# Grouped attention: the sum of four heads' projection weights on GpSimd instead of VectorE

## What was changed

The function `weight_sum` moves from VectorE's program to GpSimd's. VectorE called it after the first of a step's three score reductions; GpSimd calls it between the low parts of the next step's query weights and the low parts of this step's projection weights. The waits and the semaphore counts are the same.

```diff
@@ in GpSimd's program
+            def weight_sum(n):
+                pool.wait_ge(p_in, 16 * n + 16)
+                if not (isinstance(n, int) and n == 0):
+                    pool.wait_ge(wp_lo, PROJ * n)
+                nc.gpsimd.tensor_tensor(wsum[:], p_raw[:, 0, :], p_raw[:, 1, :], ALU.add).then_inc(wsum_sb, 1)
+                for j in range(2, QG):
+                    pool.wait_ge(wsum_sb, 3 * n + j - 1)
+                    nc.gpsimd.tensor_tensor(wsum[:], wsum[:], p_raw[:, j, :], ALU.add).then_inc(wsum_sb, 1)
+
             def work(n, e, after=True, next_x=False):
                 if after:
                     gw.q_low(pool, n + 1, 1 - e)
+                weight_sum(n)
                 for j in range(QG):
                     p_low(n, e, j)
                 p_low(n, e, QG)
@@ in VectorE's program
-            def weight_sum(n):
-                dve.wait_ge(p_in, 16 * n + 16)
-                if not (isinstance(n, int) and n == 0):
-                    dve.wait_ge(wp_lo, PROJ * n)
-                nc.vector.tensor_tensor(wsum[:], p_raw[:, 0, :], p_raw[:, 1, :], ALU.add).then_inc(wsum_sb, 1)
-                for j in range(2, QG):
-                    dve.wait_ge(wsum_sb, 3 * n + j - 1)
-                    nc.vector.tensor_tensor(wsum[:], wsum[:], p_raw[:, j, :], ALU.add).then_inc(wsum_sb, 1)
-
@@ in VectorE's work(n, ...)
                     sums(n, i)
-                    if i == 0:
-                        weight_sum(n)
```

## The program it belongs to

```python
def _L1_attn_ref(tokens, weight_qkv, weight_proj):
    SEQ, BATCH, HIDDEN = (256, 1, 512)
    NUM_HEADS, NUM_KV_HEADS, HEAD_DIM = (32, 8, 128)
    ...
    qkv = jnp.einsum('sbh,ph->sbp', tokens, weight_qkv)
    ...
    scores = jnp.einsum('bhsd,bhtd->bhst', q, k) * scale
    causal = jnp.tril(jnp.ones((S, S), dtype=bool))
    scores = jnp.where(causal, scores, jnp.finfo(scores.dtype).min)
    attn = jax.nn.softmax(scores, axis=-1)
    out = jnp.einsum('bhst,bhtd->bhsd', attn, v)
    out = out.transpose(2, 0, 1, 3).reshape(S, B, NUM_HEADS * HEAD_DIM)
    return jnp.einsum('sbe,he->sbh', out, weight_proj)
```

## Where the time went without the edit

| | |
|---|---|
| time, median of 3 (lowest, highest) | 954.23 us (953.13, 955.41) |
| profiled execution: its time, its span | 955.47 us, 953.7 us |
| TensorE busy in the span | 856.8 us (90%) |
| VectorE busy | 717.7 us (75%) |
| GpSimd busy | 384.5 us (40%) |
| ScalarE busy | 432.1 us (45%) |
| additions into `wsum` (VectorE), first and last start | 510.4 us, 889.3 us |

### Its profile

The page is one execution under the profiler, slowest core; times in us unless marked ns, Lnnn a source line. Parts: engine busy times, 40 slices in busy tenths (PEclk is TensorE's granted clock), DMA queues, the critical chain, the costliest instruction groups (busy, mean ns, idle before and its releaser), DMA issues. The chain is left out here.

```text
span 953.7 us, 13805 instructions
## 1 busy us (share of the span) xinstructions
PE 856.8 (90%) x4820; PEld 710.7 (75%) x4820; DVE 717.7 (75%) x1003; ACT 432.1 (45%) x1084; POOL 384.5 (40%) x267
## 2 busy tenths in 40 slices
PE   4688989896799998999979899999969988999977
PEld 4566777664688887888867788888857867888765
DVE  6878888885564447544467988888798889899857
ACT  3689989894333333333445333333344322334220
POOL 1344545353030000000136756666566656666352
PEclk9899999998899999999979999999989998999989
DMA  8000000000133321432312132222313321431002
GB/s 279 23 23 1 23 1 0 0 2 1 46 109 99 92 94 62 136 127 88 117 66 111 67 129 99 109 108 107 111 45 111 111 111 67 139 125 45 1 11 89
DMA packets 19869, 73.57 MB, mean 77 GB/s; under 512 B 3824, under 2 KB 3824, under 8 KB 15856
## 3 DMA queue, kind: packets, MB, share of 16 engines
q1 hardware_dynamic: 19824, 72.99, 22.0%
HBM read 70.88 MB, written 2.10 MB: 77 GB/s over the span
## 5 line engine op out<-in xcount | busy, mean ns | idle before, releaser
L407 POOL TENSOR_TENSOR a_p<-a_p,a_rinv 128x1024 f32<-128x1024 f32 x64 | 94.6, 1499 | 124.3 <-DVE a_rinv L576 124.3
L176 POOL TENSOR_TENSOR a_wq0l<-a_q_raw,a_wq0h 128x768 fp32r<-128x768 f32 x32 | 63.5, 1996 | 164.8 <-ACT a_wq0h L148 164.8
L447 ACT ACTIVATE a_p<-a_sc,a_nmax 128x256 f32<-128x256 f32 (+1 forms) x256 | 112.9, 448 | 15.2 <-DVE a_nmax L570 14.2
L1018 DVE SCALAR_TENSOR_TENSOR f_gated<-f_th,banks 128x512 f32<-128x512 f32 x28 | 19.2, 687 | 97.6 <-ACT f_th L932 97.6
L176 POOL TENSOR_TENSOR a_wq1l<-a_q_raw,a_wq1h 128x768 fp32r<-128x768 f32 x32 | 63.8, 2009 | 64.9 <-ACT a_wq1h L148 64.9
L1377 DVE TENSOR_TENSOR early<-banks,early 128x1536 f32<-128x1536 f32 (+2 forms) x48 | 58.5, 1220 | 16.6 <-PE banks L253 14.9
L932 ACT ACTIVATE f_th<-banks 128x512 f32<-128x512 f32 x28 | 16.7, 597 | 119.7 <-PE banks L253 119.7
L733 PE MATMUL a_ps_t<-ident,a_p 128*128 128x128 f32 x384 | 56.5, 285 | 3.7 <-ACT a_pt_k L472 3.7
L1384 DVE TENSOR_REDUCE a_sc<-early 128x12 f32<-128x1536 f32 (+2 forms) x48 | 58.2, 1212 | 0.6
L733 PEld LDWEIGHTS a_ps_t<-ident,a_p 128*128 128x128 f32 x384 | 44.5, 145 | 15.7 <-issue 10.0
L1264 ACT ACTIVATE a_oth<-banks 128x512 fp32r<-128x512 f32 x48 | 28.8, 600 | 57.8 <-PE banks L1578 57.7
(11 more groups left out here) (302 smaller groups left out, 2893.9 us busy)
## 6 DMA issues: line engine op xcount, KB each, us to landing
a_q_raw<-wqkv SPq DMA_DIRECT2D x15, 1536.0 KB, 6.3
a_p_raw<-wproj SPq DMA_DIRECT2D x16, 1024.0 KB, 4.8
gu_raw<-ffn SPq DMA_DIRECT2D x28, 512.0 KB, 4.1
early<-ffn SPq DMA_DIRECT2D x28, 256.0 KB, 2.6
a_xs<-hidden SPq DMA_DIRECT2D x4, 512.0 KB, 3.5
x<-hidden SPq DMA_DIRECT2D x1, 2048.0 KB, 13.9
out<-l_y SPq DMA_DIRECT2D x8, 256.0 KB, 2.2
a_q_raw<-wqkv SPq DMA_DIRECT2D x4, 384.0 KB, 3.4
```

What stands on the lines that cost most here:

```text
L176: self.nc.gpsimd.tensor_tensor(self.wq2[e][1][:, kc, :], self.q_raw[:, kc, :], self.wq2[e][0][:, kc, :].bitcast(F32), ALU.subtract).then_i ...
L407: nc.gpsimd.tensor_tensor(p[:, c % 2, :, :], p[:, c % 2, :, :], spread(rinv[:, c % 2, t, :], 2, p.shape[-1]), ALU.mult).then_inc(done, 1)
L447: last = nc.scalar.activation(p[:, c % 2, j, :], s[:, c % 2, j, :], ACT.Exp, bias=nmax[:, c % 2, j:j + 1], accum_out=rsum[:, c % 2, t, j:j ...
```

## On the chip

Run time went up by 5.3%.

The kernel with the change takes 1005.27 us (median of 4; 1003.99 to 1005.92) beside 954.75 us of the kernel before in the same runs: ratio 1.053, 95% interval 1.0511 to 1.0549. It is slower by 50.5 us where +7 was forecast.

A forecast was written before the change was run, and what follows sets the result against it. The prediction took TensorE to bound the grouped attention and summed +4 us (second-half loop), +4 (turn between the halves), +1 (norm) and -2 (last step) to +7 us: 961 us, range 953 to 971, with slower at 0.76.

The forecast's parts named there:

- TensorE sets the pace, and VectorE's relief is off the path: Grouped attention, settled step: TensorE busy 22.00 of 22.00 us, so the VectorE time taken away is mostly off the path.
- The additions cost 4.1 us on GpSimd: GpSimd, ahead of the five projection splits: three additions at about 1.35 us each, about 4.1 us.
- The exponential starts and the outputs end some 0.9 us later: Settled step: ScalarE's high part waits until 851.7, the exponential starts near 852.4 instead of 851.54, VectorE's output ends 0.9 us later.
- The loop of splits, sum, low parts and load takes 23 to 24 us, +0.6 a step in the second half: Second half: late projection weights make this loop 23 to 24 us against TensorE's 22.9; +0.6 on six steps, +4 us.
- TensorE's longer step hides it in the first half: First half: the loop's lengthening stays hidden behind TensorE's longer step, so nothing is added there.
- The turn between the halves, +4: At the turn, ScalarE already waits 7.4 us for GpSimd's last split, the exponential behind it: +4 us, fully exposed.
- The last step gains 2 us: Last step: no query split stands ahead of the sum, so VectorE really gains, about -2 us.
- Small shifts at the norm between the halves, +1: At the norm between the halves: small shifts adding +1 us.

## Looking back

### Why the prediction was wrong

The forecast was +7 us, 961 us; measured were +50.5 us, 1005.27 us.

**The cause.** The three additions push GpSimd's five low parts of the projection weights 4 us later, onto VectorE's output operations. Operations that run side by side there slow each other: the low parts took 8.8 us in place of 6.3, and VectorE's way from the exponential to the first transposed output's low part 13.1 us in place of 8.4 (3.0 of the 4.7 us beside the low parts, 1.6 in an addition beside the query split that follows them). That stretched two loops past TensorE's step of 22.9 us: in the settled steps of the second half the step became 28.2 to 29.4 us. One loop runs through the sum, its high part and the exponential behind it in ScalarE's queue; the other through the low parts and the load that waits for them. Opening either alone left the other and the time stayed (1001.95 us with the exponential ahead of the sum's high part, 1009.56 us with the load head by head); opening both gave 960.45 us. With the low parts cut to 16 columns, and so hardly any overlap, the settled steps took 22.9 us with the sum still on GpSimd (941.71 us in a single run, which leaves the low part of the projection weights out of the products). With the sum left on VectorE and the low parts only held back until the exponential, the time was 997.00 us. So neither the added work nor the exponential's waiting is the price of the settled steps; it is where the low parts land.

Point by point:

1. *TensorE sets the pace, and VectorE's relief is off the path*: right for the kernel before (22.87 us busy in a step of 22.87), and no longer true of the kernel after, where TensorE idled 3.7 us in such a step. VectorE was done with its maxima ahead of the exponential and waited for it, 4.8 us in a settled step.
2. *The additions cost 4.1 us on GpSimd*: right, 4.0 us from first start to the end of the third.
3. *The exponential starts and the outputs end some 0.9 us later*: the step that failed. The low parts were moved 4.1 us later with the durations of a step in which they lay mostly beside reductions and PSUM reads, and the outputs kept the length that they have there. They grew by 4.7 us, and the late outputs held the transposes, the query splits, the next sum and so the next exponential: a loop, where the forecast had a single shift. The trace of the kernel before had the price in another step, the first behind the turn: low parts 8.8 us, and 4.02 us for a pair of output products that took 1.81 us in the settled step. Even in the settled step two of VectorE's additions into the sum took 2.96 us beside GpSimd's query splits, where the one ahead of them took 0.68 us (at 842.28, with GpSimd idle); the forecast used the 2.96 us only as time that VectorE would get back.
4. *The loop of splits, sum, low parts and load takes 23 to 24 us, +0.6 a step in the second half*: mis-sized by the same term. Where this loop paced the steps (with the exponential ahead of the sum's high part) it took 27.8 us, 10.7 of them in low parts; with 6.3 it would have been 23.4. In the change itself the loop through the exponential was longer still, +5.2 a step over four steps of the second half (122.4 against 101.5 us).
5. *TensorE's longer step hides it in the first half*: wrong. Four steps there took 109.8 us against 97.4, +3.1 each.
6. *The turn between the halves, +4*: right in kind. GpSimd's three additions take 4.0 us ahead of the low parts that ScalarE waits for there; the whole step took 5.7 us more.
7. *The last step gains 2 us*: no gain. The last step and what follows it took 1.1 us more.
8. *Small shifts at the norm between the halves, +1*: not measured apart. The step that holds the norm took 36.5 us against 29.7, with stretched outputs in it.

A part of the loss is TensorE's clock. In one stretch of 4.20 us of a settled step it was busy for 0.47 us, waiting for the stretched outputs; the query projection behind that ran at a granted clock of 0.52, at the 1.2 GHz level, and took 5.15 us where the one ahead of the idle stretch took 2.85 at a granted clock of 1.00. Over the span the same 4820 matmuls were busy for 870.4 us against 856.8.

The Trainium skill has the rule that the forecast left out: "SBUF — State Buffer", section "SBUF: two separate sides", says that VectorE and GpSimd share one port pair, that a VectorE operation with two SBUF inputs contends for it with a GpSimd operation that reads SBUF, and that the second of them blocks until the first is done. The trace agrees: VectorE's 48-element product of two SBUF tiles took 1.22 us beside the low parts and 0.21 us where they were cut to 16 columns, while its product of 512 elements with a PSUM operand took 0.69 us beside a GpSimd split, and 0.69 us with GpSimd idle in the run with the low parts held back.

What stays open: how the 50 us divide between the two loops, since either one alone holds nearly all of them; how much of the 997.00 us comes from the stretching and how much from the load that the added wait puts off; and whether the sum at another place in GpSimd's program would cost nothing, which was not tried.

### What to carry to other kernels

When an operation is put into a queue, redraw who then runs beside whom: an engine that is 40% busy can still have its work pushed onto the one stretch where it slows the critical engine. For VectorE and GpSimd take the durations from rows in which both read SBUF at the same time, as the first step behind the turn has them here, not from the shortest or the mean. And when a delay is priced, follow it once around to the same instruction of the next step: if it comes back, it is a loop and costs its excess every step, and where two loops share the stretched part, mending one of them shows nothing.

### What the runs showed of the hardware

Where VectorE and GpSimd work side by side on SBUF operands, the extra time shows as longer instructions, not as idle time, so a busy share hides it. Beside a run of GpSimd's 128x512 low parts it came to about 1.0 us for an operation of VectorE on 48 elements a partition (0.21 to 1.22 us) as for one on 1536 (1.76 to 2.77 us); beside a 128x768 query split an addition of 1024 elements went from 1.21 to 2.84 us. GpSimd's 128x512 split went from 1.29 to 2.29 us. VectorE's reductions, with one SBUF input, stayed at 1.21 us for 1024 elements beside GpSimd's splits.
